# One-core language-model block: the filler rows of the expert buffer are issued from ScalarE's DMA queue, row by row

## The chip, the cores and the metric

The kernel is written by hand for one core of a Trainium2 chip. The metric is the device time of one execution in microseconds; lower is better. "Engines" below are TensorE (PE), VectorE (DVE), ScalarE (ACT), GpSimd (POOL) and SyncE (SP). SP computes nothing: it waits for semaphores and issues DMAs. ACT and POOL can issue DMAs too, in the order of their own instructions. The core has 16 DMA engines which all queues share.

## The reference

The input is 2 x 2048 token ids. An embedding block turns them into rows of 256 values, a local attention block adds its output, and a mixture of experts (8 experts, 2 for each token, at most 1280 tokens for each expert) adds its own:

```python
h = _L0_tok_ref(x, emb_table, proj_w, proj_b, window)          # embedding + STFT features, (2, 2048, 256)
h = h + _L0_attn_ref(_layernorm(h), Wq, bq, Wk, bk, Wv, bv)    # each token sees 5 neighbours
h = h + _L0_ffn_ref(_layernorm(h), router_w, router_b, w1, b1, w2, b2)

# in _L0_ffn_ref
cap = max(1, int(math.ceil(CF * A / E)))                       # 1280 slots for each expert
slot = jnp.where(keep, se * cap + rank, E * cap)
buf = jnp.zeros((E * cap + 1, d), x.dtype).at[slot].set(xf[st])
h = jax.nn.gelu(jnp.einsum('ecd,edf->ecf', buf, w1) + b1[:, None, :], approximate=False)
eo = jnp.einsum('ecf,efd->ecd', h, w2) + b2[:, None, :]
out = jnp.zeros_like(xf).at[st].add(eo_flat[slot] * w)
```

Slots of the buffer that no token takes are zero rows.

## The kernel before, in words

**Stages.** First the embedding tables are built: one-hot rows, a DFT by matmul, projections, and the reciprocal standard deviations of the first layer norm (`times_z`, `invert`). Two sets of `invert` are made, each for four of the eight groups of 512 tokens. Then comes the attention, one group of 512 tokens after another (`attend(g)` on each engine, g = 0 to 7), and inside it the routing of finished chunks of tokens. Last come the experts: 16 halves of 640 slots, two matmul layers each (`layer1`, `layer2`), and the scatter of their output rows into `out` by POOL.

**The first group.** DVE multiplies the token table with the inverse deviations (`normed`, L786) into `u`; PE multiplies it with a table (`table_times_u`, L1157); ACT copies the result from its PSUM bank to SBUF (`copy_g`, L533); PE makes the scores from that copy (L1164); DVE masks them (L794) and reduces them (L798), ACT takes the exponentials (L548), DVE normalises, PE transposes (L1182), and so on. Nothing else stands in for ACT's copy.

**ScalarE's program up to there.** ACT splits the expert weights into high and low halves (`pair_high(n)`, L490 and L492; POOL makes the low part in `pair_low(n)`, L438), stage by stage as the weights arrive. Between stages 4 and 12 it takes two pairs of square roots (L526), one pair for each half of the groups. After the second pair come an activation that brings in the table of the exponential (L528) and then `copy_g(0)`, `pair_high(12)` and the rest of the attention.

**The expert buffer.** `slot_rows` lies in DRAM and has 8 x 1280 slots of 272 words (1088 bytes): 256 words hold the two fp16 halves of a token's row, the next one the token's number, and 8 more the weights. Before tokens are scattered into it, every slot is given a filler row: zeros, and as the token's number a row behind the real output, so that the later scatter has somewhere to put it. The source of the filler rows is `x2w[:, 0:10, :]` in SBUF, ten rows of 272 words in each of 128 partitions, written by DVE early on (L704 and the lines behind it; semaphore `fill_ready`). The numbers of the filler rows come from the constants at column `C_PAD`. The rows of `out` behind the real output (10 tiles of 128 rows of 256 words) get zeros in the same way.

**Who waits for the fill.** `filled` counts the eight fills and the zeroing of `out`. POOL waits for all nine before it scatters its first row (L451), ACT before the first `rows_high` (L567), DVE before it writes the first token numbers (L926).

**SP's queue.** After all loads (weight stages at L323, the masks at L358), SP sends each half of the inverse deviations to DRAM (`send_inverse`, L368) and spreads the row of a group over 97 partitions (`spread_inverse(g)`, L376 and L377). The fills stand between these: two after `send_inverse(1)`, two after `spread_inverse(2)`, two after `spread_inverse(3)`, and two, with the zeroing of `out` (L407), in turn 1 of the loop that sends out the residual rows (`send_residual`, L382). In a fill (L389) slot `10 p + t` of an expert comes from partition `p`, row `t`, so each partition writes one stretch of 10 x 1088 bytes.

Of the kernel before, what the change touches and what calls it, by code (L numbers as in the profile page):

```python
# [33 lines left out]
P = 128  # L34
B, L = 2, 2048
TOK = B * L
V, NF, FR = 64, 33, 33
H, DE = 256, 179
# [4 lines left out]
NT = TOK // P  # L43
# [7 lines left out]
E, FF = 8, 512  # L51
CAP = 1280
ST = CAP // P
# [33 lines left out]
C_PAD = C_DUMP + 2 * NT  # L87
# [10 lines left out]
def build(nc, ids_frames, ids_win, window, emb, proj_w, proj_b, wq, wk, wv, bqk, bv, wr, br,  # L98
          w1, b1, w2, b2, consts, frames_of, masks, out):
    with ExitStack() as ctx:  # L100
        def sb(name, shape, dt=F32):
            return ctx.enter_context(nc.sbuf_tensor(name, shape, dt))

        def sem(name):
            return ctx.enter_context(nc.semaphore(name))
# [5 lines left out]
        con = sb("con", [P, NCONST])  # L111
# [18 lines left out]
        def carve(region, at, parts, dims, dt=F32, first=0):  # L130
            size = {F32: 4, I32: 4, F16: 2, BF16: 2}[dt]
            n = int(np.prod(dims))
            words = (n * size + 3) // 4
            ap = region[first:first + parts, at:at + words]
            if dt != F32:
                ap = ap.bitcast(dt)
            if len(dims) > 1:
                names = [f"d{i}" for i in range(len(dims))]
                ap = ap.rearrange(f"p ({' '.join(names)}) -> p {' '.join(names)}",
                                  **{m: d for m, d in zip(names[1:], dims[1:])})  # L140
            return ap
# [17 lines left out]
        x2w = carve(reg_z, NG * WIN, P, [RING, ROW])  # L159
# [46 lines left out]
        def route(dims, dt=F32):  # L206
# [44 lines left out]
        slot_rows = nc.dram_tensor("slot_rows", [E * CAP + 2 * TOK, ROW], F32, kind="Internal").ap()  # L251
# [36 lines left out]
        var_chain, r_ready, x_hi, x_lo, rows_sent, fill_ready, filled = (sem(n) for n in (  # L288
            "var_chain", "r_ready", "x_hi", "x_lo", "rows_sent", "fill_ready", "filled"))
# [30 lines left out]
        def load_stage(eng, n):  # L320

            src, k = ((w1_v, 2), (w2_v, FT))[n % 2]
            eng.dma_start(stage[n].rearrange("p (k c) -> p k c", k=k), src[:, n // 2, :, :]  # L323
                          ).then_inc(ld_stage[n % STAGES], 16)
# [7 lines left out]
        @block.sync  # L332
        def _(sp):
            sp.dma_start(ids_f, ids_frames).then_inc(ld_ids, 16)
            sp.dma_start(win_s[:, :], window).then_inc(ld_ids, 16)
            sp.dma_start(con[:, 0:C_PART], consts[:, 0:C_PART]).then_inc(ld_con_first, 16)
            sp.dma_start(ids, ids_win.partition_broadcast(V)).then_inc(ld_win, 16)
            sp.dma_start(con[:, C_PART:NCONST], consts[:, C_PART:NCONST]).then_inc(ld_con, 16)
            sp.wait_ge(t_zero, 1)
            for b in range(B):  # L340
                sp.dma_start(ta[0:V, b, 0:DE], emb).then_inc(ld_emb, 16)
            sp.dma_start(pw, proj_w).then_inc(ld_pw, 16)
            sp.dma_start(pbs[V:V + FR, :], proj_b.partition_broadcast(FR)).then_inc(ld_pw, 16)
            sp.dma_start(zall[V:V + 32, :, :], frames_of[0:32]).then_inc(ld_zc, 16)
            sp.dma_start(zall[V + 32:KZ, :, :], frames_of[32:FR + 1]).then_inc(ld_zc, 16)
            for dst, src in ((wq_s, wq), (wk_s, wk), (wv_s, wv), (wr_s[:, :, :], wr)):
                sp.dma_start(dst, src.rearrange("(k p) n -> p k n", p=P)).then_inc(ld_proj, 16)
            sp.dma_start(bqk_s[:, :, :], bqk).then_inc(ld_proj, 16)
            sp.dma_start(bv_s, bv).then_inc(ld_proj, 16)
            sp.dma_start(br_s[:, :], br.partition_broadcast(P)).then_inc(ld_proj, 16)  # L350
            sp.dma_start(b1s[:, :, :], b1).then_inc(ld_bias, 16)
            load_stage(sp, 0)
            load_stage(sp, 1)

            sp.wait_ge(enc_done, 1)
            for n in range(2, STAGES):
                load_stage(sp, n)
            sp.dma_start(mask, masks).then_inc(ld_mask, 16)  # L358
            for n in range(STAGES, 2 * E):
                sp.wait_ge(stage_free, n - STAGES + 1)  # L360
                load_stage(sp, n)


            sp.dma_start(inv_std[KZ - 1:KZ, :, :], frames_of[FR:FR + 1, 0:2, :]).then_inc(one_landed, 16)

            def send_inverse(half):
                sp.wait_ge(rinv_ready, half + 1)
                sp.dma_start(inv_dram[half * (NG // 2):(half + 1) * (NG // 2), :],  # L368
                             rinv.rearrange("p h w -> p (h w)")).then_inc(rows_sent, 16)
                sp.wait_ge(rows_sent, 16 * (half + 1))  # L370

            def spread_inverse(g):
                wait(sp, u_ready, 2 * (g - 1))
                wait(sp, inv_landed, 32 * g)
                src = inv_dram[g:g + 1, :]
                sp.dma_start(inv_std[0:EVEN, g % 2, :], src.partition_broadcast(EVEN)).then_inc(inv_landed, 16)  # L376
                sp.dma_start(inv_std[EVEN:KZ - 1, g % 2, :], src).then_inc(inv_landed, 16)  # L377

            def send_residual(g):

                sp.wait_ge(hout_ready, (g + 1) * TPG)
                sp.dma_start(out[g * TPG:(g + 1) * TPG, :, :].rearrange("t p c -> p t c"),  # L382
                             hout[:, g % 2, :, :]).then_inc(hout_sent[g % 2], 16)

            def fill(first):

                sp.wait_ge(fill_ready, 2)
                for e in range(first, first + 2):
                    sp.dma_start(slot_rows[e * CAP:(e + 1) * CAP, :].rearrange("(p t) c -> p t c", p=P),  # L389
                                 x2w[:, 0:ST, :]).then_inc(filled, 16)  # L390

            send_inverse(0)
            spread_inverse(0)
            spread_inverse(1)
            send_inverse(1)
            fill(0)
            spread_inverse(2)
            fill(2)
            spread_inverse(3)
            fill(4)  # L400

            for g in range(NG):
                if 4 <= g + 3 < NG:
                    spread_inverse(g + 3)
                if g == 1:
                    fill(6)
                    sp.dma_start(out[NT:NT + ST, :, :].rearrange("t p c -> (t p) c").rearrange(  # L407
                        "(p t) c -> p t c", p=P), x2w[:, 0:ST, 0:H]).then_inc(filled, 16)
                send_residual(g)
            for j in range(2):  # L410
                sp.wait_ge(hout_sent[j], 8 * NG)
            sp.dma_start(b2s, b2.partition_broadcast(P)).then_inc(ld_b2, 16)

            for c in range(len(CHUNKS)):
                sp.wait_ge(sent_low[c], 16 * len(chunk_tiles(c)))
            for k in range(HALVES):
                if k == 2:
                    for c in range(len(CHUNKS)):
                        sp.wait_ge(sent_high[c], 16 * len(chunk_tiles(c)))
                wait(sp, l1_done, 8 * (k - XB + 1))  # L420
                sp.dma_start_transpose(out=xT[:, k % XB, :, :],
                                       in_=slot_x[k * HALF:(k + 1) * HALF, 0:2 * H]).then_inc(landed[k % XB], 16)
                sp.dma_start(meta[:, k, :, :],
                             slot_rows.bitcast(I32)[k * HALF:(k + 1) * HALF, H:H + META].rearrange(
                                 "(s p) c -> p s c", p=P)).then_inc(landed[k % XB], 16)
# [57 lines left out]
        def _(act):  # L483
# [36 lines left out]
            for half in range(2):  # L520
                for n in (range(5, 8), range(8, 12))[half]:
                    pair_high(n)
                act.wait_ge(zm_used, NG // 2 * (half + 1))
                wait(act, rinv_ready, half)
                for hf in range(2):
                    nc.scalar.activation(sd[:, hf, :], bank[2 + hf][0:NG // 2, 0:HW], ACT.Sqrt, scale=1.0 / H,  # L526
                                         bias=epsr[0:NG // 2, 0:1]).then_inc(sd_ready, 1)
            nc.scalar.activation(warm[:, 1:2], epsr[:, :], ACT.Exp)  # L528

            def copy_g(g):  # L530
# [759 lines left out]
def constants():  # L1290

    con = np.zeros((P, NCONST), np.float32)
# [20 lines left out]
    con[:, C_BASE:C_BASE + E] = CAP * np.arange(E)  # L1313
    con[:, C_LIM:C_LIM + E] = CAP * (np.arange(E) + 1)
    con[:, C_DUMP:C_DUMP + 2 * NT] = E * CAP + np.arange(2 * NT) * P + np.arange(P)[:, None]
    con[:, C_PAD:C_PAD + ST] = TOK + np.arange(ST) + ST * np.arange(P)[:, None]


    t = np.arange(L)
# [10 lines left out]
    for g in range(NG):  # L1330
        first = (g % (NG // B)) * GRP - WCTX
# [46 lines left out]
```

## Time and profile before

| | |
|---|---|
| median of 3 runs | 467.62 us (466.77 to 468.06) |
| profiled execution | 467.62 us, of which 465.6 us are the span of the profile |
| mean TensorE clock granted | 0.859 of full speed |
| PE / DVE / ACT / POOL busy | 364.2 / 273.2 / 219.0 / 227.2 us |
| DMA | 63.10 MB in 83462 packets, mean 136 GB/s |

Read it as follows. The span is the stretch from the first to the last instruction; the time of an execution is 2.0 us longer. Before about 62 us the tables and weights are prepared, from there to about 230 us runs the attention with the routing, and behind 237 us the experts. PE has the largest share, but most of it lies in the last stage. In the attention the engines hand small pieces to one another, and the clock granted to PE changes between full and half speed. The largest total of idle time ahead of an instruction belongs to POOL's scatters, which are waiting for their rows.

### The profile page before, as it was taken

What the parts mean: (1) busy time and instruction counts of PE and PEld (TensorE: products, weight loads), DVE (VectorE), ACT (ScalarE), POOL (GpSimd) and SP (SyncE); (2) the same over time, 40 slices, a digit from 0 to 9 for tenths busy, and PEclk for the clock granted to TensorE, in tenths of its full rate; (3) what the DMA queues carried; (4) which work ended last, traced back from release to release, by engine and by line L of the source; (5) the groups of instructions that cost most, each with busy time, mean ns of one, the idle gap of its engine ahead of it and who ended that gap; (6) DMA issues with size and microseconds to landing.
All of it is one profiled execution on the core that took longest, in us unless ns stands there. A gap on an engine that the chain in (4) does not pass through costs nothing.

```text
span 465.6 us, 7030 instructions
## 1 busy us (share of the span) xinstructions
PE 364.2 (78%) x2541; PEld 274.3 (59%) x2541; DVE 273.2 (59%) x753; ACT 219.0 (47%) x472; POOL 227.2 (49%) x167
## 2 busy tenths in 40 slices
PE   3079966998995995900059999999999999999950
PEld 3067443766762763600037778888877778888740
DVE  5824663448548458875009766666777766666630
ACT  3217876565562563541036554444555554444520
POOL 1035753300345346447740666555565676646682
PEclk9999975799596597565569999999999999999995
DMA  7839719866324223253288687778877787735463
GB/s 187 214 99 377 251 37 384 369 255 223 94 91 134 81 82 122 89 182 115 101 196 153 79 109 112 104 106 107 103 113 81 95 106 108 109 40 56 55 68 34
DMA packets 83462, 63.10 MB, mean 136 GB/s; under 512 B 56176, under 2 KB 77041, under 8 KB 82050
## 3 DMA queue, kind: packets, MB, share of 16 engines
q1 hardware_dynamic: 68836, 43.25, 34.1%
q0 software_dynamic: 14592, 19.41, 25.7%
q8 instruction: 20, 0.33, 0.3%
q14 instruction: 14, 0.11, 0.1%
HBM read 16.09 MB, written 36.06 MB: 112 GB/s over the span
## 4 chain that ended last, share of the span: by engine, by line
PE 61%; DVE 12%; POOL 9%; issue 6%; DMA 6%; ACT 2%; SPq 1%; ACTq 0%; DVEq 0%; POOLq 0%
PE bank L1261 20%; PE bank L1275 17%; POOL out L474 6%; PE bank L1192 3%; POOL slot_rows L451 3%; PE bank L1157 3%; PE bank L1205 3%; PE bank L1194 2%; PE bank L1182 2%; PE bank L1206 2%; DMA out<-reg_h,meta 2%; PE bank L1164 2%; DMA con<-consts 2%; PE bank L1069 1%; ACT reg_a L548 1%
## 5 line engine op out<-in xcount | busy, mean ns | idle before, releaser
L474 POOL DMA_INDIRECT out<-reg_h,meta x80 | 128.0, 1600 | 90.1 <-DVE reg_h L1038 57.8
L1261 PE MATMUL bank<-reg_z,w1s 128*128 128x320 f16 x768 | 108.8, 303 | 26.0 <-DMA meta<-slot_rows 26.0
L1275 PE MATMUL bank<-w2s,reg_h 128*128 128x256 f16 x960 | 107.3, 273 | 2.0 <-DVE reg_h L1030 2.0
L1261 PEld LDWEIGHTS bank<-reg_z,w1s 128*128 128x128 f16 x768 | 75.7, 99 | 55.9 <-issue 26.1
L451 POOL DMA_INDIRECT slot_rows<-reg_z,slots x64 | 64.2, 1003 | 89.5 <-DVE reg_z L966 73.0
L1275 PEld LDWEIGHTS bank<-w2s,reg_h 128*128 128x128 f16 x960 | 93.7, 98 | 14.1 <-DVE reg_h L1030 2.3
L641 ACT ACTIVATE reg_a<-bank,b1s 128x320 f32<-128x320 f32 x128 | 67.4, 527 | 37.4 <-PE bank L1261 33.1
L1038 DVE SCALAR_TENSOR_TENSOR reg_h<-reg_p,meta,reg_h 128x256 f32<-128x256 f32 x80 | 38.8, 485 | 55.8 <-ACT reg_h L653 49.3
L653 ACT ACTIVATE reg_h<-bank,meta 128x256 f32<-128x256 f32 x80 | 37.9, 474 | 68.2 <-PE bank L1275 64.9
L1028 DVE TENSOR_SCALAR reg_h<-reg_a 128x320 f16<-128x320 f32 x128 | 49.9, 390 | 33.5 <-DMA slot_rows<-reg_z,slots 27.1
L1030 DVE SCALAR_TENSOR_TENSOR reg_h<-reg_a,reg_h 128x320 f16<-128x320 f32 x128 | 63.0, 492 | 4.4
L1205 PE MATMUL bank<-ta,reg_a 98*128 98x265 f32 x64 | 25.7, 491 | 8.2 <-issue 6.0
L1206 PE MATMUL bank<-tb,reg_a 98*128 98x265 f32 x64 | 24.0, 464 | 0.0
L438 POOL TENSOR_TENSOR w1s<-reg_h,w1s 128x1024 f16<-128x1024 f32 x6 | 12.8, 2130 | 21.6 <-ACT w1s L492 21.6
L1205 PEld LDWEIGHTS bank<-ta,reg_a 98*128 98x128 f32 x64 | 14.0, 241 | 13.2 <-issue 7.3
L1182 PE MATMUL bank<-con,reg_a 128*128 128x128 f32 x32 | 12.3, 386 | 10.9 <-DVE reg_a L806 9.2
L794 DVE TENSOR_TENSOR reg_a<-bank,reg_a 128x264 f32<-128x264 f32 x16 | 6.2, 427 | 22.6 <-PE bank L1164 22.6
L1192 PE MATMUL bank<-reg_a 128*98 128x128 f32 x64 | 19.1, 390 | 0.4 <-ACT reg_a L555 0.4
L966 DVE SCALAR_TENSOR_TENSOR reg_z<-reg_h,r,reg_z 128x256 f16<-128x256 f32 x32 | 13.6, 480 | 8.4 <-ACT reg_z L567 8.2
L600 ACT ACTIVATE reg_h<-bank 128x265 f32<-128x265 f32 x32 | 12.3, 383 | 12.1 <-PE bank L1206 7.2
L1206 PEld LDWEIGHTS bank<-tb,reg_a 98*128 98x128 f32 x64 | 15.1, 236 | 3.7
L1069 PE MATMUL bank<-reg_a,reg_h 128*33 128x77 f32 (+1 forms) x68 | 6.7, 270 | 13.1 <-DVE reg_h L714 13.1
(167 smaller groups left out, 426.5 us busy)
## 6 DMA issues: line engine op xcount, KB each, us to landing
slot_rows<-reg_z SPq DMA_DIRECT2D x8, 1360.0 KB, 9.5
reg_h<-w SPq DMA_DIRECT2D x12, 512.0 KB, 8.6
out<-reg_p SPq DMA_DIRECT2D x8, 512.0 KB
reg_w<-w SPq DMA_DIRECT2D x4, 512.0 KB, 10.2
reg_a<-inv_rows SPq DMA_DIRECT2D x8, 193.5 KB
out<-reg_z SPq DMA_DIRECT2D x1, 1280.0 KB, 13.0
out<-reg_h,meta POOLq DMA_INDIRECT x80
reg_a<-masks SPq DMA_DIRECT2D x1, 1056.0 KB, 12.9
```

Of the source, the lines that this page charges most:

```text
L451: nc.gpsimd.indirect_dma_start(out=slot_rows, out_offset=bass.IndirectOffsetOnAxis(ap=slots[:, side, n:n + 1], axis=0), in_=x2w[:, n % RIN ...
L474: nc.gpsimd.indirect_dma_start(out=out.rearrange("t p c -> (t p) c"), out_offset=bass.IndirectOffsetOnAxis(ap=meta[:, k, s, 0:1], axis=0), ...
L641: nc.scalar.activation(gel[:, n % GB, :], bank[n % 4][:, 0:CH], ACT.Gelu, bias=b1s[:, e, f:f + 1], scale=1.0 / (X_SCALE * W_SCALE)).then_i ...
L653: nc.scalar.activation(y[:, k % 2, s, :], bank[4 + n % 4][:, 0:H], ACT.Copy, scale=metaf[:, k, s, 1 + e:2 + e]).then_inc(y_scaled, 1)
L1028: ts(hT[:, k % 2, 0, f, cols], gel[:, n % GB, :], X_SCALE, None, ALU.mult).then_inc(hi_ready, 1)
L1030: stt(hT[:, k % 2, 1, f, cols], gel[:, n % GB, :], X_SCALE, hT[:, k % 2, 0, f, cols], ALU.mult, ALU.subtract).then_inc(lo_ready, 1)
L1038: stt(y[:, k % 2, s, :], b2s[:, e, :], metaf[:, k, s, 1 + e:2 + e], y[:, k % 2, s, :], ALU.mult, ALU.add).then_inc(y_ready, 1)
L1192: mm(bank[2][0:KZ, t * P:(t + 1) * P], ut[:, t, :], prT[:, t * P:(t + 1) * P], start=True, stop=False)
L1205: mm(bank[6 + t % 2][:, 0:OW], zq[:, t * P:(t + 1) * P], ta_b, start=True, stop=False)
L1206: mm(bank[6 + t % 2][:, 0:OW], yT[:, t * P:(t + 1) * P], tb_b, start=False, stop=True).then_inc(o_done, 1)
L1261: last = mm(bank[n % 4][:, 0:CH], w1s[:, wp, e, kt, f * P:(f + 1) * P], xT[:, k % XB, 2 * xp + kt, c * CH:(c + 1) * CH], start=(kt == 0 an ...
L1275: last = mm(bank[4 + n % 4][:, 0:H], hT[:, k % 2, hp, f, s * P:(s + 1) * P], w2s[:, wp, e, f, :], start=(f == 0 and hp == 0 and wp == 0), ...
```

## The change

Three things are done. The function `fill` and its calls, and the zeroing of `out`, are taken out of SP's program. ACT gets all nine DMAs in one go, after the second pair of square roots and ahead of the activation that brings in the table of the exponential. And the order of the rows is another: slot `128 t + p` of an expert now comes from partition `p`, row `t`, for the fills and for the zeroing of `out` alike, and the constants at `C_PAD` are changed to match, so that every slot holds the same filler row as before. In DRAM, two rows of one partition now lie 128 rows apart.

```diff
--- before.py
+++ after.py
@@ -382,30 +382,16 @@
                 sp.dma_start(out[g * TPG:(g + 1) * TPG, :, :].rearrange("t p c -> p t c"),
                              hout[:, g % 2, :, :]).then_inc(hout_sent[g % 2], 16)
 
-            def fill(first):
-
-                sp.wait_ge(fill_ready, 2)
-                for e in range(first, first + 2):
-                    sp.dma_start(slot_rows[e * CAP:(e + 1) * CAP, :].rearrange("(p t) c -> p t c", p=P),
-                                 x2w[:, 0:ST, :]).then_inc(filled, 16)
-
             send_inverse(0)
             spread_inverse(0)
             spread_inverse(1)
             send_inverse(1)
-            fill(0)
             spread_inverse(2)
-            fill(2)
             spread_inverse(3)
-            fill(4)
 
             for g in range(NG):
                 if 4 <= g + 3 < NG:
                     spread_inverse(g + 3)
-                if g == 1:
-                    fill(6)
-                    sp.dma_start(out[NT:NT + ST, :, :].rearrange("t p c -> (t p) c").rearrange(
-                        "(p t) c -> p t c", p=P), x2w[:, 0:ST, 0:H]).then_inc(filled, 16)
                 send_residual(g)
             for j in range(2):
                 sp.wait_ge(hout_sent[j], 8 * NG)
@@ -525,6 +511,11 @@
                 for hf in range(2):
                     nc.scalar.activation(sd[:, hf, :], bank[2 + hf][0:NG // 2, 0:HW], ACT.Sqrt, scale=1.0 / H,
                                          bias=epsr[0:NG // 2, 0:1]).then_inc(sd_ready, 1)
+            act.wait_ge(fill_ready, 2)
+            for e in range(E):
+                act.dma_start(slot_rows[e * CAP:(e + 1) * CAP, :].rearrange("(t p) c -> p t c", p=P),
+                              x2w[:, 0:ST, :]).then_inc(filled, 16)
+            act.dma_start(out[NT:NT + ST, :, :].rearrange("t p c -> p t c"), x2w[:, 0:ST, 0:H]).then_inc(filled, 16)
             nc.scalar.activation(warm[:, 1:2], epsr[:, :], ACT.Exp)
 
             def copy_g(g):
@@ -1313,7 +1304,7 @@
     con[:, C_BASE:C_BASE + E] = CAP * np.arange(E)
     con[:, C_LIM:C_LIM + E] = CAP * (np.arange(E) + 1)
     con[:, C_DUMP:C_DUMP + 2 * NT] = E * CAP + np.arange(2 * NT) * P + np.arange(P)[:, None]
-    con[:, C_PAD:C_PAD + ST] = TOK + np.arange(ST) + ST * np.arange(P)[:, None]
+    con[:, C_PAD:C_PAD + ST] = TOK + np.arange(ST) * P + np.arange(P)[:, None]
 
 
     t = np.arange(L)
```

## Rows read from the trace of the kernel before

**Rows 1.** the page's part 2, 40 slices of 11.6 us each
```profile
PEclk9999975799596597565569999999999999999995
...
GB/s 187 214 99 377 251 37 384 369 255 223 94 91 134 81 82 122 89 182 115 101 196 153 79 109 112 104 106 107 103 113 81 95 106 108 109 40 56 55 68 34
```

**Rows 2.** the chain of waits, window 62 to 75: start us, us, what
```profile
64.63 2.04 PE bank L1157 x2
...
66.69 0.60 ACT reg_a L533
```

**Rows 3.** timeline of ACT: start us, us, engine, line, what, idle before
```profile
61.58 0.81 ACT L526 ACTIVATE reg_a<-bank,epsr 4x258 f32<-4x258 f32 x2
62.40 1.28 ACT L528 ACT_TABLE_LOAD   x1
63.70 0.20 ACT L528 ACTIVATE reg_a<-epsr 128x1 f32<-128x1 f32 x1
66.69 0.60 ACT L533 ACTIVATE reg_a<-bank 98x512 f32<-98x512 f32 x1 [2.79 <-PE bank L1157]
```

**Rows 4.** timeline of SP's DMA queue, issues of the filler rows
```profile
69.44 0.84 SPq L389 DMA_DIRECT2D slot_rows<-reg_z  x2
...
72.39 2.31 SPq L389 DMA_DIRECT2D slot_rows<-reg_z  x2
...
98.75 0.94 SPq L407 DMA_DIRECT2D out<-reg_z  x1
```

**Rows 5.** who waited for a DMA, window 60 to 125: us, times, longest
```profile
DVE reg_a L786 <- DMA reg_a<-inv_rows: 2.5, 1, 2.5
```

**Rows 6.** the page's part 6: KB of one DMA, us to landing
```profile
slot_rows<-reg_z SPq DMA_DIRECT2D x8, 1360.0 KB, 9.5
reg_h<-w SPq DMA_DIRECT2D x12, 512.0 KB, 8.6
...
out<-reg_z SPq DMA_DIRECT2D x1, 1280.0 KB, 13.0
```

**Rows 7.** timelines of DVE and POOL: first users of the filled rows
```profile
113.14 0.17 DVE L926 CAST reg_z<-con 128x8 int32<-128x8 f32 x1
...
122.46 1.26 POOL L451 DMA_INDIRECT slot_rows<-reg_z,slots  x1 [37.03 <-DVE reg_z L966]
```

**Rows 8.** DMA issues by line: ns min/median/max of one issue
```profile
L389 SPq DMA_DIRECT2D slot_rows<-reg_z x8: 357/724/1255, 69.4 to 98.3; - x8
...
L382 SPq DMA_DIRECT2D out<-reg_p x8: 372/393/401, 96.0 to 202.8; - x8
```

**Rows 9.** timeline of SP's DMA queue, weight stages and masks
```profile
30.19 4.62 SPq L323 DMA_DIRECT2D reg_h<-w  x8
34.85 2.79 SPq L358 DMA_DIRECT2D reg_a<-masks  x1
```

**Rows 10.** windows: us, busy (count) of five engines, PEclk, DMA share, GB/s
```profile
30.00:34.85 4.85, 1.95 (x13) 1.60 (x12) 2.52 (x6) 0.00 (x0) 0.00 (x0) 0.87 0.74 234
34.85:37.64 2.79, 2.79 (x13) 2.79 (x12) 0.00 (x0) 2.31 (x4) 0.00 (x0) 0.61 1.01 345
69.40:70.40 1.00, 0.89 (x6) 0.49 (x4) 0.79 (x3) 0.07 (x1) 1.00 (x1) 0.50 0.34 141
70.40:76.00 5.60, 1.74 (x7) 0.88 (x7) 3.06 (x7) 4.21 (x12) 1.77 (x2) 0.50 1.01 410
...
107.00:110.00 3.00, 3.00 (x22) 2.79 (x22) 2.55 (x8) 1.56 (x5) 0.00 (x0) 1.00 1.06 370
```

**Rows 11.** DMA issues by line: ns min/median/max of the transposes
```profile
L421 SPq DMA_TRANSPOSE reg_z<-slot_rows x16: 2542/3081/3686, 230.5 to 396.7; - x16
```

**Rows 12.** timeline of PE: the score matmuls of three groups
```profile
96.25 1.17 PE L1164 MATMUL bank<-reg_a 98*128 98x132 f32 x8
...
107.25 1.17 PE L1164 MATMUL bank<-reg_a 98*128 98x132 f32 x8
...
123.13 2.13 PE L1164 MATMUL bank<-reg_a 98*128 98x132 f32 x8
```

## The prediction, made before the changed kernel was run

> **What bounds the kernel now.** I read the page's slices first. The clock granted to PE is mostly full before 64 us and behind 237 us, and changes between half and full in the attention between them; the DMA engines move 369 to 384 GB/s in the two slices where SP's fills begin, and half of that or less behind 116 us [rows 1]. So the fills have the DMA engines to themselves for a while, and bandwidth is not what the attention lacks. Then I read the chain of waits near 62 us, as that is where ACT gets the nine DMAs. It goes from PE's product with the table straight to ACT's copy of it: the matmuls start at 64.63, last 2.04 us, and the copy starts at 66.69, 0.02 us behind their end [rows 2]. From there on each engine hands over to the next, and nothing else is under way that could be brought forward. A delay of this copy is a delay of the whole attention, and so of the experts behind it.
>
> The timeline of ACT shows how much room there is ahead of the copy. The second pair of square roots ends at 62.39, the table load and the small activation behind it end at 63.90 (1.5 us), and ACT then idles 2.79 us until PE has its product [rows 3]. So if the nine issues hold ACT for S us, the copy is late by S - 2.8 us. The prediction is a value for S.
>
> **What the change takes away from SP.** SP's fills take 0.84 us for the first pair and 2.31 us for the second, and the zeroing of `out` 0.94 us [rows 4]. Nobody waited for what stood behind them: in the whole stretch from 60 to 125 us the one wait for a DMA is DVE's 2.5 us for the spread of group 0, ahead of all fills [rows 5]. The transfer that comes last, the zeroing of `out`, is issued at 98.75 and lands 13.0 us later, at 111.75 [rows 4, 6]; its first user is DVE's L926 at 113.14, with no idle time ahead of it, and POOL's first scatter comes at 122.46, waiting for its rows from DVE [rows 7]. I take 0 for this part, at most 0 to 0.3 us of gain. An earlier fill makes a margin of 1.4 us longer, and no one needs it.
>
> **What it adds to ACT.** First the number of pieces. A fill moves 1360 KB [rows 6]. Before, it is 128 stretches of 10,880 bytes; after, it must be 1280 stretches of 1088 bytes, as two rows of a partition are 128 slots apart. The zeroing of `out` has 1280 stretches of 1024 bytes in both versions, since its source leaves out 16 words of each row. In sum 9 x 1280 = 11,520 pieces and 8 x 1.393 + 1.311 = 12.45 MB.
>
> What does one issue cost when nothing is in its way? 512 pieces (L382) take 0.39 us, 128 pieces of a fill 0.36 us at least [rows 8], and 1280 pieces 0.94 us [rows 4]. So 9 x 0.94 = 8.5 us, if each issue only had to be worked through. The lower end is 9 x 0.36 = 3.2 us.
>
> But one row says that an issue can also have to wait. Eight weight stages are issued from 30.19 to 34.81, on average 0.58 us each, and the masks right behind them take 2.79 us, although they are only 128 pieces [rows 9]. Work out what was pending. The eight stages are four with 256 and four with 512 pieces, 3072 pieces in 4.19 MB, 1365 bytes on average. From 30 to 34.85 us the DMA engines moved 234 GB/s x 4.85 = 1.13 MB, so 3.06 MB, or 2240 pieces, were pending when the masks' issue began. During its 2.79 us they moved 345 x 2.79 = 0.96 MB more, which leaves 2.10 MB or 1540 pieces [rows 10]. I read this as a bound on what can be pending on a queue: somewhere between 1540 and 2240 pieces, the issuing engine has to stand until the DMA engines have taken pieces off. The transposes' issues of 2.5 to 3.7 us are in line with it, or with long generation [rows 11].
>
> Nothing in the old program puts more than that ahead of the fills. The new one does with its second DMA: 2 x 1280 = 2560 pieces. From then on ACT issues at the speed of the transfers.
>
> The Trainium skill (Perfetto Trace Analysis, section "DMA Instruction — HWDGE (DVE, Sync)") describes the recorded span of such an issue as lasting until all its descriptors are made, while the DMA engines begin earlier when there are more of them than the buffer takes. The masks' row with its 2.79 us agrees; by it the issue time is the transfer time once the buffer is full, as in the sum that follows.
>
> The sum. (a) First bytes: the first old fill is issued at 69.44; in the window 69.40 to 70.40 only 141 GB/s were moved against 410 in the next, a third, so moving starts some 0.6 us behind the issue [rows 4, 10]. In the new program that is 62.4 + 0.6 = 63.0. (b) Bytes that must be gone when the ninth issue ends: with the middle, 1890 pieces of 1.05 KB, 2.0 MB may still be pending, so 10.45 MB. (c) Rate: large pieces go at 410 GB/s, 1024-byte pieces at 370 (window 107 to 110) [rows 10]; the new pieces are close to the second, so 10.45 MB / 370 GB/s = 28.2 us. (d) The ninth issue ends at 91.2; S = 28.8 us; the copy comes at 92.7 instead of 66.69, 26.0 us late. From there the same work runs as before. The profiled execution is 467.62 us, the same as the median, and 467.6 + 26.0 = 493.6. I say 494.
>
> Ends of this sum: 2240 pieces pending (2.38 MB) at 410 GB/s give 24.6 us, so 490. 1540 pieces (1.64 MB) at the 345 GB/s of the window behind 34.85, with 1 us for SP's own transfers beside it, give 32.3 us, so 498. The clock may shift either by some 3 us: half-speed stretches need not fall on the same work. Own range of this case: 487 to 501.
>
> What is queued behind the waiting instruction: on ACT the table load, `copy_g(0)` and the weight halves 12 to 15; for these POOL waits, and PE and DVE wait for the copy. None of it has its own way around. SP's spreads are in time anyhow, as `u` of the next groups moves with the rest.
>
> **Rivals.**
> *Only the work of issuing counts.* The queue takes all 11,520 pieces without holding ACT. S = 8.5 us, delay 5.7 us, 473. With the lower end (3.2 us) 468, with 1.5 us for each issue (half of a 2560-piece transpose [rows 11]) 478. For it: 0.94 us for L407 with other fills pending [rows 4]; against it: the masks' 2.79 us. The Trainium skill (DMA: Bandwidth & Descriptors, section "Issuing engines are not separate DMA queues") calls the issuing time usually small against the DMA itself; that rule is on this rival's side, and the masks' row speaks against it here.
>
> *A deeper queue for ACT*, twice the upper bound: 4480 pieces, 4.7 MB pending, 7.75 MB / 370 = 21 us, delay 18.8 us, 486.
>
> *Slow row writes.* Pieces that jump 139 KB in DRAM could be written more slowly than any 1 KB row here. At two thirds of 370 GB/s the 10.45 MB take 42 us: delay 40 us, 508. Against it: L382 writes 1024-byte pieces that jump 131 KB, and is in no row slow.
>
> *Faster than before.* One mechanism: issues of 0.36 us, a delay of 0.4 us, and the small shift makes one half-speed stretch of PE fall away. From 96.25 to 107.25 a group took 11.0 us, and from there to 123.13 it took 15.9 [rows 12], with the clock at half in its last part [rows 1]; one such stretch less is worth up to 4.9 us: 463. It decides only if one issue stays below (2.8 + 4.9) / 9 = 0.85 us, less than the 0.94 us measured for 1280 pieces.
>
> *The change doesn't do what it says*: the DMAs still go in 128 large pieces. S = 9 x 0.72 (the median of L389 [rows 8]) = 6.5 us, 471. It is counted with the first rival.
>
> **Chances.** Forecast 0.70; issue work only 0.12; deeper queue 0.07; slow writes 0.05; faster 0.03; within 0.3% (3 us of hidden issue work and no shift) 0.03. 0.3%, or 1.4 us, is about what a measurement of this kernel can tell from no change. So faster 0.03, same 0.03, slower 0.94. The range of 8 in 10 is 480 to 503: it holds the forecast's case, the deeper queue and part of the slow writes, and leaves out the first rival.
>
> **What would show it.** In the timeline of ACT, nine DMA issues from 62.4 on: the first about 1 us, from the third on some 3.5 us each (1280 x 1.088 KB / 370 GB/s = 3.8), the table load at about 91, `copy_g(0)` at about 92.7, PE idle for some 25 us ahead of L1164, and windows of 63 to 91 at about 370 GB/s. From `copy_g(0)` on, the distances between the same instructions as before. Issues that each take about 1 us would show the first rival; a first long issue only at the fourth or fifth, the deeper queue; windows below 300 GB/s, slow writes. It would be wrong if PE's idle time came out short although ACT is late, or if work behind the experts' start took up the delay.

## The result, and the profile after

| | before | after |
|---|---|---|
| median | 467.60 us (466.77 to 468.06, 4 runs) | 490.37 us (487.94 to 494.67, 4 runs) |
| ratio to before | | 1.0526 (95% interval 1.0484 to 1.0569) |
| span of the profiled execution | 465.6 us | 493.8 us |
| mean TensorE clock granted | 0.859 | 0.836 |

The changed kernel is 22.8 us slower by the medians, 24.6 us by the ratio of the runs paired on the chip. The profiled execution took 495.8 us, 5 us above the median of the timed ones; 2.5 of them are located below, beside the second profile of this kernel.

The page after, its slices and its DMA part, to be set beside [rows 1] and [rows 6]. The fills are now queue q10, ACT's.

```profile
PE   3179820299989769783004999999999999999960
...
PEclk9999965559967857856555999999999999999995
...
GB/s 201 177 150 378 172 329 349 359 24 39 80 0 127 151 23 100 145 77 122 165 113 191 138 90 101 108 103 106 104 104 103 106 109 103 105 44 56 53 74 32
...
q10 hardware_dynamic: 11664, 12.45, 7.8%
...
slot_rows<-reg_z ACTq DMA_DIRECT2D x8, 1360.0 KB, 14.1
```

A slice is 12.3 us here. In the sixth to eighth slice (61.7 to 98.8 us) PE stands at 2, 0 and 2 tenths, while the DMA engines move 329, 349 and 359 GB/s. The 11,664 packets of q10 are 9 x 1280 pieces and 16 small packets for each DMA.

The timeline of ACT, where [rows 3] showed 2.79 us of idle time ahead of the first copy (L524 is the old L533, and further down L1155 the old L1164):

```profile
61.01 1.06 ACT L478 ACTIVATE w2s<-reg_w 128x1024 f16<-128x1024 f32 x1
61.26 1.17 ACTq L516 DMA_DIRECT2D slot_rows<-reg_z  x2
61.97 0.81 ACT L512 ACTIVATE reg_a<-bank,epsr 4x258 f32<-4x258 f32 x2
62.45 24.14 ACTq L516 DMA_DIRECT2D slot_rows<-reg_z  x6
86.63 3.70 ACTq L518 DMA_DIRECT2D out<-reg_z  x1
90.35 1.28 ACT L519 ACT_TABLE_LOAD   x1 [27.58 <-issue]
91.65 0.20 ACT L519 ACTIVATE reg_a<-epsr 128x1 f32<-128x1 f32 x1
91.76 0.58 ACT L524 ACTIVATE reg_a<-bank 98x512 f32<-98x512 f32 x1
```

Two issues take 1.17 us together, the next six 24.14 us, 4.0 us each, and the ninth 3.70. ACT computes nothing from 62.8 to 90.35, and its first copy starts at 91.76 instead of 66.69, 25.1 us late. The chain of waits splits the six into 2.85, 5.08, 4.02, 3.64, 4.26 and 3.82 us. PE's score matmuls tell the same from their side, in the list of who waited for whom:

```profile
PE bank L1155 <- ACT reg_a L524: 25.8, 1, 25.8
```

Behind the copy nothing is regained, and for a while nothing more is lost. The score matmuls of [rows 12] started at 96.25, 107.25 and 123.13; they now start at 121.3, 132.3 and 148.17, each 25.0 us later.

### The profile page after: what moved, and what is told of

It is laid out like the page before. It is cut to its first block, busy times and chain, and to the rows that moved or that the text cites. A ratio compares the mean times of both kernels' runs of the same rounds, so it can differ in the third digit from the quotient of the medians.

```text
span 493.8 us, 7029 instructions
## 1 busy us (share of the span) xinstructions
PE 366.5 (74%) x2541; PEld 276.0 (56%) x2541; DVE 274.0 (55%) x753; ACT 219.5 (44%) x472; POOL 227.3 (46%) x167
## 3 DMA queue, kind: packets, MB, share of 16 engines
q10 hardware_dynamic: 11664, 12.45, 7.8%
## 4 chain that ended last, share of the span: by engine, by line
PE 57%; DVE 12%; POOL 8%; ACTq 6%; issue 5%; DMA 5%; ACT 4%; SPq 1%; another core or an unknown queue 0%; DVEq 0%; POOLq 0%
PE bank L1252 19%; PE bank L1266 17%; POOL out L460 5%; ACTq L516 5%; POOL slot_rows L437 3%; PE bank L1183 3%; PE bank L1173 2%; PE bank L1155 2%; PE bank L1196 2%; PE bank L1148 2%; PE bank L1185 2%; DMA out<-reg_h,meta 2%; PE bank L1197 2%; DMA con<-consts 2%; PE bank L1060 1%
## 5 line engine op out<-in xcount | busy, mean ns | idle before, releaser
L1155 PE MATMUL bank<-reg_a 98*128 98x132 f32 x64 | 13.2, 368 | 25.8 <-ACT reg_a L524 25.8
L1196 PE MATMUL bank<-ta,reg_a 98*128 98x265 f32 x64 | 26.7, 506 | 7.6 <-issue 4.9
L1155 PEld LDWEIGHTS bank<-reg_a 98*128 98x128 f32 x64 | 11.2, 260 | 27.5 <-ACT reg_a L524 27.1
L1197 PE MATMUL bank<-tb,reg_a 98*128 98x265 f32 x64 | 25.1, 482 | 0.0
L1173 PE MATMUL bank<-con,reg_a 128*128 128x128 f32 x32 | 12.3, 385 | 12.5 <-DVE reg_a L797 10.8
L591 ACT ACTIVATE reg_h<-bank 128x265 f32<-128x265 f32 x32 | 12.3, 385 | 16.0 <-PE bank L1197 7.4
```

The source lines that it names most:

```text
L1155: last = mm(bank_s[t // 2][:, (t % 2) * KEYS:(t % 2 + 1) * KEYS], gT[:, t * P:(t + 1) * P], u[:, t * P:t * P + KEYS], start=True, stop=True)
L1196: mm(bank[6 + t % 2][:, 0:OW], zq[:, t * P:(t + 1) * P], ta_b, start=True, stop=False)
L1197: mm(bank[6 + t % 2][:, 0:OW], yT[:, t * P:(t + 1) * P], tb_b, start=False, stop=True).then_inc(o_done, 1)
```

## The experiments

In each group the kernels ran on one chip, beside the kernel before; where its time was another than 467.6 us, the ratio is to be read and not the times. Theory Q is that of the prediction: a DMA's issue holds the issuing engine when too many pieces are pending on its queue.

**The place alone** (act_big): all nine DMAs on ACT, in the old order of rows.

```diff
-                act.dma_start(slot_rows[...].rearrange("(t p) c -> p t c", p=P),
+                act.dma_start(slot_rows[...].rearrange("(p t) c -> p t c", p=P),
```

> All nine DMAs stay on ACT, but in the old order of rows: 8 x 128 pieces of 10,880 bytes and 1280 pieces of 1024 bytes, the same bytes as in the changed kernel. Theory Q (the issuing engine is held when about 2600 to 3000 pieces are pending, the bytes don't count): 2304 pieces in all, so nothing holds ACT beyond 0.4 to 1.3 us for each issue; ACT is occupied 4 to 11 us, the copy L533 of before comes 0 to 7 us late, 468 to 475 us. Rival M (the queue is bounded by bytes, about 2.8 MB, which is what was pending ahead of the first long issue): ACT is held as long as in the changed kernel, about 490 us.

Measured: 476.30 against 471.53 us, ratio 1.0106 (1.0071 to 1.0141), 5.0 us of the 24.6. Its ACT timeline:

```profile
60.03 0.88 ACTq L516 DMA_DIRECT2D slot_rows<-reg_z  x2
60.94 1.00 ACTq L516 DMA_DIRECT2D slot_rows<-reg_z  x1
61.97 6.89 ACTq L516 DMA_DIRECT2D slot_rows<-reg_z  x5
68.89 1.26 ACTq L518 DMA_DIRECT2D out<-reg_z  x1
```

ACT is occupied 10.1 us, near the upper end of what theory Q allowed, and its first copy starts at 71.58. When the ninth issue ended, at 70.15, the queue had moved 3.4 of its 12.45 MB. So 9.1 MB were pending, three times rival M's 2.8, and M falls. But large pieces are not free either: the first three issues take 0.36 to 0.46 us, the next five 1.24 to 1.57. Moving data alone doesn't do it, as the third took 0.36 us (61.18 to 61.54) while 484 GB/s were moved.

**The order of rows alone** (sp_rows): the row-wise DMAs at their old places on SP (here as in act_big only the line of the fill is shown; the zeroing of `out` and the constants at `C_PAD` go with it).

```diff
-                    sp.dma_start(slot_rows[...].rearrange("(p t) c -> p t c", p=P),
+                    sp.dma_start(slot_rows[...].rearrange("(t p) c -> p t c", p=P),
```

> The new order of rows alone, all DMAs at their old places on SP. Theory Q: SP, not ACT, is held in its second and third pair of fills for some 7 us each, but the spreads are wanted later than they come, and nobody waits for SP: 467.6 us, within 2 us. Rival W (row-wise writes to DRAM themselves slow the kernel, by late spreads or a late last fill): from 470 us up, with DVE waiting for a DMA ahead of its multiplication L786 or of L926.

Measured: 471.68 against 471.53 us, ratio 0.9998 (0.9976 to 1.0020). No change. SP's queue, beside [rows 4]:

```profile
70.24 1.12 SPq L389 DMA_DIRECT2D slot_rows<-reg_z  x2
71.46 2.87 SPq L376 DMA_DIRECT2D reg_a<-inv_rows  x1
74.38 1.07 SPq L377 DMA_DIRECT2D reg_a<-inv_rows  x1
75.49 3.55 SPq L389 DMA_DIRECT2D slot_rows<-reg_z  x2
```

SP is held as ACT was: even the spread L376, 0.31 us before the first fill, takes 2.87 us behind 2560 pieces. The forecast of 7 us for the second and third pair of fills was too high, since a part of the hold falls on the spreads ahead of them: the pairs take 3.55 and 2.77 us. But the only wait for a DMA up to 125 us is still the 2.5 us of [rows 5]. So neither half of the change makes the loss alone; place alone costs 5 us, order alone none, both together 24.6.

**How many go free** (act_n2, act_n4): two or four fills on ACT, row-wise, the rest as before on SP.

```diff
+            for e in range(2):     # act_n4: range(4)
+                act.dma_start(slot_rows[...].rearrange("(t p) c -> p t c", p=P), ...)
```

> Two of the eight fills on ACT at the changed kernel's place and in its order of rows, the other six and the zeroing of out on SP as before. Theory Q: 2560 pieces pass without holding ACT (0.4 and 0.7 us in the changed kernel's trace), inside ACT's idle time ahead of its first copy: 467.6 us, within 1.5. Rival P (each row-wise fill costs ACT its share, a ninth of the 22.8 us by which the change made the time longer): 5 us more, 472.7.

> Four of the eight fills on ACT, the rest as before. Theory Q: the third and fourth issue are held (3.2 and 5.1 us in the changed kernel's trace), the fourth ends 9.5 us behind the start of the first; the first copy of ACT comes at about 72.2 instead of 67.1: 5 us late, 472.5 us, between 471 and 474. Rival P (a ninth of the lost time for each fill): 10 us, 477.7.

Measured: two, 470.78 against 471.53 us, ratio 0.9995 (0.9972 to 1.0019), no change; four, 475.74 us, ratio 1.0091 (1.0059 to 1.0123), 4.3 us. ACT's queue and its first copy, two fills and then four:

```profile
60.57 1.34 ACTq L530 DMA_DIRECT2D slot_rows<-reg_z  x2
...
66.39 0.60 ACT L537 ACTIVATE reg_a<-bank 98x512 f32<-98x512 f32 x1 [2.80 <-PE bank L1161]
```

```profile
61.65 1.17 ACTq L530 DMA_DIRECT2D slot_rows<-reg_z  x2
62.85 7.52 ACTq L530 DMA_DIRECT2D slot_rows<-reg_z  x2
...
71.81 0.58 ACT L537 ACTIVATE reg_a<-bank 98x512 f32<-98x512 f32 x1
```

With two fills the idle time ahead of the copy is the same 2.8 us as before; they ran in the shadow of activations. With four, the third and fourth take 7.52 us. The cost has a threshold, as theory Q has it; rival P has none.

**The same DMAs, not in one go** (act_spread): nine row-wise DMAs on ACT, one at a time between ACT's own instructions.

```diff
+            fill(0)                                    # at the place of the change
             copy_g(0)
+            fill(1)
             pair_high(12)
             ...                                        # fill(2) behind exps, fill(3) behind copy_g(1),
+            fill(4)                                    # and two in each of attend(0) and attend(1)
```

> The same nine row-wise DMAs, all on ACT, but one at a time between ACT's own work: one at the old place, four between the first copies and weight halves, two in each of the first two groups' turns. Theory Q: never more than two are pending, each costs ACT 0.4 to 0.9 us, 4 to 8 us in sum, of which a part lies in ACT's idle time: 468 to 473 us. Rival T (what is lost is DMA time that the attention needs): the transfers now lie beside the attention and the loss stays, above 480 us.

Measured: 467.94 against 467.24 us, ratio 1.0018 (0.9997 to 1.0039), which can't be told from no change. The issues of the fills by line (ns, min/median/max), and two windows:

```profile
L518 ACTq DMA_DIRECT2D slot_rows<-reg_z x8: 378/379/1527, 60.6 to 93.5; - x8
```

```profile
80.00:90.00 10.00, 10.00 (x39) 8.23 (x38) 2.58 (x8) 6.67 (x17) 4.21 (x2) 0.60 1.11 356
90.00:100.00 10.00, 9.43 (x53) 6.62 (x51) 4.69 (x12) 6.00 (x19) 0.00 (x0) 1.00 1.13 351
```

The median issue costs 0.38 us, for 1280 pieces. The longest, 1.53 us at 81.85, is the third within 4 us. By the packets that its queue had moved, some 1960 pieces were pending when it began and some 1460 when it ended, so it was held as those of the changed kernel were. The DMA engines move 351 to 356 GB/s beside a PE that is busy 94% and more, so the attention doesn't need their time, and rival T falls. This kernel has the queue and the order of rows of the changed one, and not its loss: what costs is that the nine stand in one row ahead of the copy. It is not faster than the kernel before.

**What the held time goes by** (act_544, act_2176, act_5440): half rows, two rows, or five rows to a piece.

```diff
+                for c in (0, ROW // 2):                              # act_544: two DMAs for a fill
+                    act.dma_start(slot_rows[..., c:c + ROW // 2]..., x2w[:, 0:ST, c:c + ROW // 2])
+                act.dma_start(slot_rows[...].rearrange("(t p r) c -> p t (r c)", p=P, r=2), ...)   # r=5: act_5440
```

> Each fill of the changed kernel cut into two DMAs, one for the first and one for the second half of every row: 16 DMAs of 1280 pieces of 544 bytes and the zeroing of out, the same bytes in nearly twice the pieces. If the held time goes by bytes at the 350 GB/s of the changed kernel (theory Q1): 12.45 MB less the 2800 pieces pending at the end (2.1 MB), 29.5 us, about 492 us. If it goes by pieces, 323 a microsecond as in the changed kernel (rival Q2): 20,250 pieces, 59 us of moving, about 520 us.

> The changed kernel with two rows to a piece: 8 x 640 pieces of 2176 bytes and 1280 of 1024. Theory Q with the time of a piece from two runs (1088 bytes at 349 GB/s are 3.12 ns, 544 bytes at 288 GB/s are 1.89 ns, so 0.66 ns and 2.26 ns for each 1000 bytes more, 5.6 ns for 2176 bytes): the first four issues are free, the ninth ends when about 2850 pieces are pending, so 3550 x 5.6 ns = 20 us of moving, ACT free at about 82, the copy 17 us late, 484 us (481 to 487). Rival L (only the number of DMAs counts once the DMA engines are busy, 1.3 us each as with the large pieces): 12 us for ACT, 473 to 476 us.

> Five rows to a piece: 8 x 256 pieces of 5440 bytes and 1280 of 1024, 3328 in all. Theory Q: the limit of about 2850 pending pieces is met by the last issue alone. What the issues cost before that is open: with 128 pieces of 10,880 bytes they took 1.3 us each once the engines moved data. Theory Q-a (an issue waits for the piece that is in work, so it goes with the size of a piece): 0.7 us each for 5440 bytes, ACT occupied 7 us, 470 to 472 us. Rival Q-b (a fixed 1.3 us for each issue beside running transfers): ACT occupied 11 us, 473 to 476 us.

Measured: act_544, 501.58 against 467.24 us, ratio 1.0721 (1.0683 to 1.0759); act_2176, 485.61 against 468.65 us, ratio 1.0364 (1.0318 to 1.0410); act_5440, 474.81 us, ratio 1.0122 (1.0080 to 1.0164). Windows of the changed kernel, then two of act_544, then two of act_2176 (last column GB/s). In those from 70.00 on no engine computes, and beside the fills only one group's spreads move.

```profile
70.00:90.00 20.00, 0.00 (x0) 0.00 (x0) 0.00 (x0) 0.00 (x0) 0.00 (x0) 0.50 1.12 351
```

```profile
62.00:97.89 35.89, 2.77 (x18) 1.71 (x18) 5.85 (x4) 1.11 (x3) 2.77 (x2) 0.56 1.17 281
70.00:90.00 20.00, 0.00 (x0) 0.00 (x0) 0.00 (x0) 0.00 (x0) 0.00 (x0) 0.50 1.23 288
```

```profile
62.00:78.25 16.25, 3.08 (x18) 1.71 (x18) 5.81 (x4) 1.35 (x3) 2.99 (x2) 0.63 0.99 362
...
70.00:78.00 8.00, 0.00 (x0) 0.00 (x0) 0.00 (x0) 0.00 (x0) 0.00 (x0) 0.50 1.03 380
```

For act_544 both theories miss: 33.7 us more than before lie between Q1's 24 and Q2's 52. A piece takes 1088 / 351 = 3.10 ns in the changed kernel and 544 / 288 = 1.89 ns here: neither per byte nor per piece, but some 0.7 ns for each piece and 2.2 ns for each 1000 bytes. With these two terms act_2176 was forecast at 5.6 ns a piece and 484 us; it showed 2176 / 380 = 5.7 ns, and its ratio makes 484.6 of 467.6. Its fourth issue took 2.55 us, where the first four were expected to go free. Rival L's 473 to 476 falls. For act_5440 the open question went to Q-b, the fixed cost:

```profile
L516 ACTq DMA_DIRECT2D slot_rows<-reg_z x8: 430/1326/1691, 61.5 to 69.4; - x8
```

Its issues take 1.33 us in the median although there are only 256 pieces in each, and 5.7 us more than before is the 473 us of that rival. Its condition, running transfers, is not what counts, though: again the third issue takes 0.36 us (62.62 to 62.98, 468 GB/s moving), and those from the fourth on 1.26 to 1.69. What the long ones here and in act_big have in common is three or more DMAs ahead of them on the queue. Why they take 1.3 us was not settled.

**A second profile of the changed kernel** (after_again).

> The changed kernel once more, for a second profile of it. The first profile was of an execution of 495.8 us, its other executions took 487.9 to 494.7. If the difference is the granted clock of PE in the attention (theory C), a second profile has its first copy on ACT again 25 us later than before, and any difference from 25 us in the span comes behind it, in stretches at half clock. If it is the fill (rival F), ACT is held for a different time: the ninth issue ends elsewhere than at 90.3 us.

Measured: 492.64 against 467.24 us, ratio 1.0526 (1.0486 to 1.0565), the same as the first time. This profiled execution took 492.6 us with a span of 490.6, 25.0 more than before. ACT's first copy starts at 91.58. From 143 us on (before) and 168 us on (after), up to the first expert matmul, the windows are: before, the first profile of after, the second.

```profile
143.00:237.60 94.60, 46.24 (x190) 31.01 (x189) 53.03 (x224) 32.93 (x97) 51.64 (x52) 0.61 0.35 117
```

```profile
168.00:265.50 97.50, 48.08 (x190) 32.10 (x189) 53.27 (x225) 33.19 (x97) 51.68 (x52) 0.59 0.34 116
```

```profile
167.90:262.50 94.60, 46.20 (x189) 30.91 (x187) 52.95 (x224) 33.01 (x97) 51.82 (x52) 0.61 0.36 119
```

The same work takes 94.6, 97.5 and 94.6 us at a mean clock of 0.61, 0.59 and 0.61 of full speed, so the first profile holds 2.9 us that are no part of the change. But the clock is only the smaller part of them. Most lies in one stretch, here in the chain of waits of the first profile, then in DVE's timeline of the first and of the second:

```profile
173.50 2.06 another core or an unknown queue
```

```profile
175.58 0.18 DVE L795 RECIPROCAL reg_a<-reg_a 128x4 f32<-128x4 f32 x1 [1.89 <-remote]
175.79 0.71 DVE L797 TENSOR_TENSOR reg_a<-reg_a 128x528 f32<-128x528 f32 x1
```

```profile
173.82 0.71 DVE L797 TENSOR_TENSOR reg_a<-reg_a 128x528 f32<-128x528 f32 x1 [1.23 <-DVE reg_a L795]
```

PE waits for L797 in both. At the score matmuls ahead of this stretch (161.98 and 161.72) the first profile is 0.26 us behind the second, at those after it (185.74 and 183.76) 1.98, so 1.7 us come from a wait of DVE whose cause the profile doesn't name. The next group of tokens, with PE busy nearly throughout, then takes 13.80 us at a clock of 0.78 against 12.98 at 0.83:

```profile
185.74:199.54 13.80, 13.23 (x56) 9.79 (x55) 5.49 (x14) 7.42 (x23) 5.94 (x7) 0.78 0.29 100
```

```profile
183.76:196.74 12.98, 12.41 (x57) 9.14 (x56) 5.49 (x14) 7.32 (x23) 5.95 (x7) 0.83 0.30 106
```

So 0.8 us go with the lower clock, and the loss of the change is the 25 us ahead of the copy. Rival F falls, as the ninth issue ends at 90.15 here and at 90.33 in the first profile. Theory C holds for the place of the difference, behind the copy, and for about a third of its size.

## Why the prediction was right, point by point

494 us was forecast and 490.4 measured; by the ratio the loss is 24.6 us where 26.4 was forecast. The mechanism and its size held, and the terms of the sum held less well than their result.

- *The place of the delay and the 2.8 us of room.* Held. ACT is held till 90.33, the copy follows 1.4 us later, and the experts with it.
- *(a) The start.* Missed by about 1 us. The sum let ACT begin at 62.4, behind the square roots. The first issue starts at 61.26 instead, while the activation ahead is still at work and the square roots have yet to begin. From the issue to moving data it was 0.9 us and not 0.6: between 61.90 and 62.20 the DMA engines moved 7 GB/s, in the next 0.3 us 316.
- *The price of an issue with nothing in its way.* 0.94 us was taken for 1280 pieces, from L407 [rows 4]. The first issue takes 0.42 us, the median in act_spread 0.38. L407 was not free when it was measured: two fills had been issued right before it. This term decided the first rival and not the forecast.
- *Which issue is held first.* The text lets ACT go at the speed of the transfers from the second on, and at its end from the third on, with 3.5 us each beside a working that gives 3.8. The second took 0.71 us, the third was the first to be held, and the held ones took 4.0 us on average.
- *(b) What may be pending.* This term was mis-sized: 1890 pieces were taken, and 2950 are pending. From 62.00 to 90.33 the DMA engines moved 343 GB/s x 28.33 = 9.72 MB, of which 0.4 MB are two spreads on SP; 12.45 - 9.3 = 3.1 MB are pending, 1.3 of it the ninth DMA itself. Without it 1.8 MB or 1670 pieces. The error is in reading the masks' row: its 1540 pieces leave out the masks' own 128, and a DMA of 1280 puts its own on top. Counted alike, without the DMA's own pieces, the issue goes through at 1670 here, at 1540 with the masks, and from the bytes that ACT's queue had moved by then at about 1460 in act_544 (16 issued, 9.65 MB moved by 97.9) and 1290 in act_2176 (7 issued, 5.56 MB moved by 78.25). In bytes these four are 1.8, 2.1, 0.8 and 2.8 MB. So it is the number of pieces, as forecast, some 1300 to 1700 ahead of the DMA's own.
- *(c) The rate.* 370 GB/s were taken, from a window of 1024-byte pieces; the 1088-byte pieces go at 351. What makes 6% more bytes in a piece slower was not tested.
- *The sum.* 28.2 us of moving were forecast, 28.1 were needed (62.2 to 90.33). That they agree is luck: 9.3 MB had to be gone and not 10.45, which is 3.1 us less at 370 GB/s. Against it stand the lower rate (1.4 us), SP's two spreads of 0.4 MB, which the middle of the sum left out (1.2 us), and a slower start (0.4 us, 325 GB/s from 62 to 70).
- *SP's part at nothing.* Held: sp_rows and act_n2 show no change.
- *Nothing taken up behind the start of the attention.* Held: 25.0 us at each of the three score matmuls, 25.0 us at the end of the second profile. The clock's share was put at up to 3 us either way; 0.8 us of what set the two profiles apart goes with it.

The Trainium skill (DMA: Bandwidth & Descriptors, section "Issuing engines are not separate DMA queues"), which stood on the other side, says that the time to initiate a DMA is usually small against the DMA itself. That agrees with the median of act_spread, 0.4 us against about 4 us of moving; in the changed kernel nine issues take 29 us.

## What to carry to other kernels

Before a DMA is moved to an engine that computes, count its pieces, the stretches that are contiguous on both sides, and not its bytes or its instructions: a few DMAs of 1280 pieces went free, and from the third on each held the engine for the time in which the DMA engines moved as much. A queue that only waits (SP here) bears that without loss; on a computing engine issue one DMA at a time between its own work, or keep the pieces large, which cost 5.0 us here instead of 24.6. And ask of a long issue in a trace what was pending ahead of it, as one such row (the masks' 2.79 us) foretold this loss before the change was run.

## What the runs showed of the hardware that was not expected

- ACT's DMA issues run ahead of its activations: the first starts at 61.26 while L478 runs (61.01 to 62.07), with the square roots L512 behind it in time although ahead of it in the program. The table load and the copy behind the DMAs wait for all nine issues.
- The rate by size of a piece, SBUF to DRAM, in windows with little else (the spreads of one group): 544 bytes 288 GB/s, 1088 bytes 351, 2176 bytes 380.
- Large pieces don't make all issues cheap. From the fourth in a row on an issue took about 1.4 us, for 128 pieces of 10,880 bytes as for 256 of 5440; the first three took 0.36 to 0.53.
- A full queue of ACT does not hold SP. In the changed kernel, in the middle of an issue by ACT that was held for 4 us, SP's two spreads of a group took what they take beside SP's own large fills in the kernel before, 0.33 and 1.12 us (78.95 and 79.32):

```profile
73.61 0.31 SPq L376 DMA_DIRECT2D reg_a<-inv_rows  x1
73.97 1.09 SPq L377 DMA_DIRECT2D reg_a<-inv_rows  x1
```
